# Second layer norm: from one GpSimd instruction to one ScalarE activation with a 128x1 bias product on GpSimd

## What was changed

The subtraction of the mean and the multiplication by the reciprocal deviation, `(x + nm) * rs2`, become `x * rs2 + nm * rs2`. The 128x512 work is an Identity activation on ScalarE, placed after `keys` in the step; GpSimd computes the 128x1 product `nm * rs2` at the place where it made the norm. One semaphore is added.

```diff
-            def second_norm(t):
+            def second_shift(t):
                 pool.wait_ge(rs2_ready, t + 1)
-                wait(pool, x2T_ready, t - 1)
-                nc.gpsimd.tensor_scalar(x2n[:, t % 2, :], xa[:, t, :], nm[:, t:t + 1], rs2[:, t:t + 1],
-                                        ALU.add, ALU.mult).then_inc(x2n_ready, 1)
+                nc.gpsimd.tensor_tensor(nmr2[:, t:t + 1], nm[:, t:t + 1], rs2[:, t:t + 1],
+                                        ALU.mult).then_inc(nmr2_ready, 1)
...
                 if at(s, LAG_NORM) is not None:
-                    second_norm(at(s, LAG_NORM))
+                    second_shift(at(s, LAG_NORM))
...
+            def second_norm(t):
+                act.wait_ge(nmr2_ready, t + 1)
+                wait(act, x2T_ready, t - 1)
+                nc.scalar.activation(x2n[:, t % 2, :], xa[:, t, :], ACT.Identity,
+                                     scale=rs2[:, t:t + 1], bias=nmr2[:, t:t + 1]).then_inc(x2n_ready, 1)
...
                 if at(s, 0) is not None:
                     keys(at(s, 0))
+                if at(s, LAG_NORM) is not None:
+                    second_norm(at(s, LAG_NORM))
```

More of the change, by code:

```diff
@@ L128, in wkv_moe_kernel @@
         rs2 = sb("rs2", [P, TILES], F32)
+        nmr2 = sb("nmr2", [P, TILES], F32)
         logits = sb("logits", [P, TILES, E], F32)
@@ L249, in wkv_moe_kernel @@
         rs2_ready = sem("rs2_ready")
+        nmr2_ready = sem("nmr2_ready")
         x2n_ready = sem("x2n_ready")
```

## The program it belongs to

```python
x = x + wkv(time_decay, time_first, k=layernorm(x), v=ctx_2048)   # scan over 256 tokens
h = layernorm(x)                       # (h - mean) / sqrt(var + 1e-5): the second norm
logits = h @ gate_w.T                  # 8 experts
sel = top_k(logits.sum(axis=0), 2)     # one pair for all tokens
rw = softmax(logits[:, sel])
for k in (0, 1):
    y[k] = gelu(h @ w1[sel[k]] + b1[sel[k]]) @ w2[sel[k]] + b2[sel[k]]   # DFF 2048
x = x + sum(rw[:, k] * y[k])
```

## The kernel as it stood

| | before |
|---|---|
| time, median of 3 | 800.82 us (800.68 to 801.24) |
| profiled execution | 800.26 us, span 798.5 us |
| TensorE busy | 734.1 us (92%) |
| VectorE busy | 415.0 us (52%) |
| ScalarE busy | 296.5 us (37%) |
| GpSimd busy | 87.3 us (11%) |
| mean granted TensorE clock | 0.949 of full speed |

### One profiled run, no edit

The page is one execution under the profiler, slowest core; times in us unless marked ns, Lnnn a source line. Parts: engine busy times, 40 slices in busy tenths (PEclk is TensorE's granted clock), DMA queues, the critical chain, the costliest instruction groups (busy, mean ns, idle before and its releaser), DMA issues.

```text
span 798.5 us, 10394 instructions
## 1 busy us (share of the span) xinstructions
PE 734.1 (92%) x3513; PEld 356.8 (45%) x3513; DVE 415.0 (52%) x681; ACT 296.5 (37%) x459; POOL 87.3 (11%) x83
## 2 busy tenths in 40 slices
PE   3355669999999999999999999999999999999998
PEld 2335554444444444444444444444444444444443
DVE  6999977853346334733463345434552355333333
ACT  4456664453335333422243223322343335333330
POOL 2689950000000000000000000000000000000000
PEclk9565579999999999999999999999999999999999
DMA  9200005130002000200012000300030000000112
GB/s 316 109 2 0 1 1 181 57 106 0 1 2 106 0 1 0 75 30 0 0 31 74 0 0 0 105 0 0 0 105 0 0 0 1 0 1 8 46 52 105
DMA packets 17095, 30.27 MB, mean 38 GB/s; under 512 B 800, under 2 KB 2984, under 8 KB 17072
## 3 DMA queue, kind: packets, MB, share of 16 engines
q1 hardware_dynamic: 16896, 29.89, 10.8%
q10 hardware_dynamic: 176, 0.09, 0.0%
HBM read 25.78 MB, written 4.19 MB: 38 GB/s over the span
## 4 chain that ended last, share of the span: by engine, by line
PE 81%; POOL 7%; DVE 6%; issue 3%; DMA 2%; ACT 0%; SPq 0%; POOLq 0%; DVEq 0%
PE ps L1132 14%; PE ps L1134 14%; PE ps L1133 14%; PE ps L1089 13%; PE ps L1091 13%; PE ps L1090 13%; POOL arena_s L433 3%; POOL arena_t L418 2%; POOL arena_y L427 1%; DMA xa<-in_x_dram 1%; DVE arena_t L661 1%; DVE arena_t L669 1%; POOL arena_y L439 1%; DVE bn L629 1%; DVE arena_v L941 1%
## 5 line engine op out<-in xcount | busy, mean ns | idle before, releaser
L598 ACT ACTIVATE arena_t<-ps,bias,gsc 128x512 f32<-128x512 f32 x128 | 99.1, 774 | 339.0 <-PE ps L1091 339.0
L941 DVE SCALAR_TENSOR_TENSOR arena_v<-arena_t,scale,arena_v 128x512 f16<-128x512 f32 x128 | 95.0, 750 | 200.8 <-ACT arena_v L602 200.7
L1132 PE MATMUL ps<-arena_y,arena_v 128*128 128x512 f16 x512 | 194.1, 379 | 1.2 <-DVE xa L970 1.1
L1133 PE MATMUL ps<-arena_y,arena_v 128*128 128x512 f16 x512 | 194.0, 379 | 0.0
L1134 PE MATMUL ps<-arena_y,arena_v 128*128 128x512 f16 x512 | 194.0, 379 | 0.0
L1091 PE MATMUL ps<-xh,arena_y 128*128 (+1 forms) x496 | 188.0, 379 | 0.0
L1090 PE MATMUL ps<-xl,arena_y 128*128 (+1 forms) x496 | 188.0, 379 | 0.0
L1089 PE MATMUL ps<-xh,arena_y 128*128 (+1 forms) x496 | 188.0, 379 | 0.0
L970 DVE SCALAR_TENSOR_TENSOR xa<-ps,rwd,xa 128x512 f32<-128x512 f32 x128 | 95.4, 750 | 145.4 <-PE ps L1134 142.7
L602 ACT ACTIVATE arena_v<-arena_t,scale 128x512 f16<-128x512 f32 x128 | 92.4, 722 | 7.5 <-DVE scale L827 1.3
L1132 PEld LDWEIGHTS ps<-arena_y,arena_v 128*128 128x128 f16 (+1 forms) x512 | 50.1, 98 | 63.3 <-DVE xa L970 3.7
(11 more groups left out here) (129 smaller groups left out, 490.6 us busy)
## 6 DMA issues: line engine op xcount, KB each, us to landing
stage<-in_L_ffn_w_dram SPq DMA_DIRECT2D x15, 1024.0 KB, 5.1
arena_v<-in_ctx_dram SPq DMA_DIRECT2D x4, 1024.0 KB, 14.1
out_dram<-xa SPq DMA_DIRECT2D x16, 256.0 KB, 2.0
xa<-in_x_dram SPq DMA_DIRECT2D x3, 1024.0 KB, 12.2
xa<-in_x_dram SPq DMA_DIRECT2D x4, 256.0 KB, 3.8
stage<-in_L_ffn_w_dram SPq DMA_DIRECT2D x4, 256.0 KB, 3.4
arena_t<-in_L_ffn_b_dram SPq DMA_DIRECT2D x2, 256.0 KB, 6.8
b1rows<-in_L_ffn_b_dram ACTq DMA_DIRECT2D x1, 64.0 KB
```

Of the source, the lines that this page charges most:

```text
L598: nc.scalar.activation(g32[:, f, :], psA[f], ACT.Gelu_apprx_tanh, scale=gsc[:, par, f:f + 1], bias=bias[:, par, f:f + 1]).then_inc(g_ready, 1)
L941: nc.vector.scalar_tensor_tensor(hl[:, bass.ds(n, 1), f, :].rearrange("p a t -> p (a t)"), g32[:, f, :], scale[:, par, HID:HID + 1], hh[:, ...
L1132: nc.tensor.matmul(psB[t], hid_h, w2h[:, par, f, :], start=(f == 0), stop=False)
L1133: nc.tensor.matmul(psB[t], hid_h, w2l[:, par, f, :], start=False, stop=False)
```

## Measured

The edit hardly moved the run time (+0.31%).

The changed kernel takes 803.29 us against 800.68 us for the kernel before in the same comparison: ratio 1.0031, interval 1.0023 to 1.0039. It is slower by 2.6 us.

What follows compares the result with a forecast made beforehand. VectorE and GpSimd, holding each other up, were taken to bound the recurrence, ScalarE the steps after it; expert stage unchanged. 800.8 - 2.8 + 3.1 gave about 801.1 us, range 799.3 to 803.2.

Steps and rivals of the forecast that it cites:

- The gain while the recurrence runs: Before the expert stage: removing GpSimd's norm gains 1.5 us in five steps and 1.3 in three (5.4 for 5.82), about 2.8.
- my 0.31 us a step: Five recurrence steps without a first norm: VectorE's multiply falls from 1.03 to 0.72 us, 1.5 us in all.
- 0.6 us more in each of the last steps: After the recurrence, steps of 1.75 us set by ScalarE: the activation adds about 0.6 us to some five, 3.0 us.
- The last tile: Its path swaps 0.77 us for 0.71 and an extra hop through GpSimd, some 0.1 us more.
- an extra hop through GpSimd: Last tile's path: the trip over GpSimd, counted within that path's some 0.1 us more.
- The price of the held product: During the recurrence: the tiny product is held until the scans end, delays ScalarE and gives up the gain: 803 us.
- The strongest way to the other side: During the recurrence: VectorE limits only because GpSimd blocks it; steps fall to about 4.9 us, gain 5 against loss 3, 798.9.

## Review

### Why the prediction missed the loss

I forecast 801.1 us, between 799.3 and 803.2, most likely within 0.2% of before, with a chance of 0.31 for slower. It came out at 803.29 us, 0.31% slower: just above the range, in the direction of the forecast, but not in the class I held likeliest.

The main cause: after the recurrence ScalarE sets the pace, and the change gave it a further 128x512 activation for each of the last tiles. That costs 2.8 us in five steps, 0.7 us in each of those that had been 1.75 us long. A second cause of 2.0 us is a stall where the recurrence ends, and 0.5 us follow behind the last norm. Against these 5.2 us stand 2.5 us gained in nine steps while the recurrence runs, where VectorE, busy throughout, is no longer held up by GpSimd's large instruction in its multiply. With the activation used only for tiles 0 to 8 the kernel took 798.39 us, 2.35 less than before: the gain without the loss. With an activation added to the kernel before for tiles 9 to 15, whose result nobody reads, it took 804.26 us, 3.5 more, and the five steps 12.26 us against 9.58 before and 12.35 with the change: the occupancy without any new dependence.

- **The gain while the recurrence runs, put at 2.8 us: right.** The three steps in which GpSimd also norms for the first layer norm went from 5.82 to 5.37 us (I said 5.4), the five behind them from 5.37 to 5.10 (5.06 by my 0.31 us a step), 2.66 us together; a ninth step lost 0.12, which leaves 2.54. VectorE's multiply fell from 1.03 to 0.72 us in all eight, and VectorE had next to no idle time in either kernel. So the gain is the multiply's in the five, and for the greater part in the three, and not that of an earlier handover to TensorE. That the multiply's stretch came from the large GpSimd instruction that ran into it rests on the two traces; the run that put such an instruction back beside the product disturbed more than that (5.92 us a step, 810.25 us, with the multiply at 0.72 us) and neither confirms nor denies it.
- **0.6 us more in each of the last steps, five of them, 3.0 us: right in kind.** The norm is 0.80 us long and the next activation starts 0.70 us after it. Five steps grew by 2.77 us and not by 3.5, since two of them had been longer than 1.75 us before (2.05 and 2.29).
- **The last tile, put at 0.1 us: mis-sized.** It is 0.49. The four transposes of the last tile took 1.11 us against 0.66, at a granted clock of 0.50, the 1.2 GHz level, against 1.00, the 2.4 GHz level, before. In the two steps ahead, at a granted clock of 1.00 in both kernels, TensorE had been busy for 1.69 of 4.90 us, against 2.05 of 3.50 before. The kernel before with the extra activation shows the same fall, to 0.50, and the same 0.5 us. The Trainium skill, page "TensorE: Matmul & The Clock Gate", section "Part 1: The HAM clock gate", says that a gate passes half or all of TensorE's clock pulses by how busy the engine has been; the trace agrees in direction, with the less busy stretch followed by the lower clock. That the lower share of busy time is the cause was not tested apart.
- **The step that failed: an extra hop through GpSimd counted for the last tile alone.** I wrote that the product might be held by the scans and give up the gain, but gave it no term in the sum. It is held: 1.11 us beside VectorE's scan, 0.19 us without. In the nine steps of the recurrence this costs 1.2 us in all (46.70 us without products, 47.91 with them), which the measured gain already contains. At the end of the recurrence it costs 2 us. ScalarE starts the norm of tile 8 only at 98.41, after 1.78 us idle, and works through the square, logarithms and exponentials queued behind it. Tile 9's product stands behind a 128x512 multiply of the recurrence in GpSimd's queue, so ScalarE is idle for a further 0.87 us before that tile's norm. Only then comes the logarithm of the recurrence's last unit, 2.1 us after its input is ready, against 0.1 us before. With the products of tiles 8 and 9 alone left out, 2.2 us came back, and the stretch from the last denominator to the norm of tile 10 fell from 6.59 to 4.53 us. The late norm of tile 8 is not enough by itself: with the activation for tiles 0 to 8 and tile 9 normed by GpSimd, that stretch took 4.64 us, although ScalarE had been idle for 1.79 us before tile 8's norm. In the last steps, where I would have looked for it, the trip costs nothing, because it runs under another activation: without any product those five steps took 12.42 us.
- **The price of the held product, 803 us: the wrong road.** The measured 803.29 us lies close to it, and that is luck. The gain was not given up, 2.5 us of it stayed, and the loss came at the end of the recurrence, which I had not named. By my own terms a lost gain would have been 800.8 + 3.1 = 803.9 us, outside the range that I gave.
- **The strongest way to the other side, 798.9 us with VectorE's steps at 4.9 us: did not come.** The steps stayed at 5.10 with the product and 5.03 without it (without any product the last five steps of the recurrence took 25.17 us, from 73.65 to 98.82).

The Trainium skill, page "SBUF — State Buffer", section "Who interferes with whom", says that a VectorE instruction with two inputs in SBUF contends with a GpSimd instruction that reads SBUF, and the same page, section "SBUF: two separate sides", that the one that starts first gets the shared pair of ports for its whole length. The trace agrees on the product: issued at 97.26, behind a scan that had started at 97.05, it ended at 98.37, and the scan at 98.39. It agrees on the other order too: with the extra GpSimd instruction, a 128x512 multiply of the recurrence, held until the first scan's end, ran on to 104.07, and the second scan took 2.14 us in place of 1.20. It does not account for the kernel before: there the 128x512 norm, issued at 94.23 behind the start of the first scan, did not run between the two scans but ended at 96.89, 0.4 us after the second, and the multiply behind the scans took 1.03 us in place of 0.72. These measurements stand, and their cause stays open.

### What to carry to other kernels

Before work moves to another engine, ask for each stage which engine sets its pace: ScalarE had 17 us without work in 50 while the recurrence ran (33.21 busy of 50.45) and under 1 us in 9.58 in the steps behind it, and the change paid in the first and cost in the second. A split by tile index, the activation for tiles 0 to 8 and GpSimd for the rest, kept the gain alone, 798.39 us against 803.29. And a tiny instruction in another engine's in-order queue can cost what stands ahead of it and what it is held up by, here 1.11 us and more, and not its own 0.19 us. Look for its effect where one stage ends and the next begins: here the late engine cost 1.2 us in nine steps of the recurrence and 2 us at their end.

### What the runs showed of the hardware

- A GpSimd product of 128x1 takes 0.19 us alone and 1.11 us when issued just behind the start of a VectorE scan with two inputs in SBUF. Shrinking the instruction from 128x512 to 128x1 did not free it of the wait, but it ended with the first scan, where the large one had ended after both (2.66 us, against 0.77 us alone).
- The wait works in both directions, by the order of issue: with GpSimd's queue later by one instruction, it was VectorE's second scan that took 0.9 us longer, and the step grew from 5.10 to 5.92 us.
- A back-to-back 128x512 Identity activation from SBUF has a length of 0.80 us in the trace, but the next activation starts 0.70 us after it.
